# Sparse experts: four landings of token rows, padding stored later, first weights loaded during routing; dense experts: a third PSUM bank

## The diff under test

Sparse stages: the third landing is split in two (tiles 32 to 47 and 48 to 63), so the blocks start their landings at 0, 9, 25 and 41. GpSimd stores 64 tiles' rows at the head of the expert block where it stored 96, and the last 32 three at a time, one batch ahead of each block's result stores. The first four blocks' weights are loaded in the routing block. The eight stores of padding rows move from the end of the routing block to SyncE's program behind block 8. VectorE computes a fourth phase of the tables beside blocks 8 to 11. Dense stages: the two down banks become three, used in turn, and the transposes of the gates go through the bank of the transposes back (`out_ps`) instead of their own.

```diff
@@ dense @@
-        y_ps = [ps(f"y_ps{i}") for i in (0, 1)]
-        out_ps, gate_ps = ps("out_ps"), ps("gate_ps")
+        y_ps = [ps(f"y_ps{i}") for i in range(BANKS)]      # BANKS = 3
+        out_ps = ps("out_ps")
...
-                if c == 0 and at > 0:
-                    pe.wait_ge(y_gated, 2 * (PAIRS * g + p))
+                first = 2 * (PAIRS * g + p)
+                if c == 0 and first + 2 > BANKS:
+                    pe.wait_ge(y_gated, first + 2 - BANKS)
...
-                            last = nc.tensor.matmul(y_ps[half][out, :], down[inputs, p, square, :],
+                            last = nc.tensor.matmul(y_ps[(first + half) % BANKS][out, :], down[inputs, p, square, :],
...
                 if g > 0:
                     pe.wait_ge(x_added, g)
+                if g < 2:
+                    pe.wait_ge(gates_copied, g + 1)
@@ sparse @@
-LANDED = ((0, SPLIT), (SPLIT, 2 * SPLIT), (2 * SPLIT, TILES))
+LANDED = tuple((t0, t0 + SPLIT) for t0 in range(0, TILES, SPLIT))
...
-SPANS = ((0, 9), (9, 17), (17, 25), (25, 37), (37, 48), (48, 60), (60, ALL_SLOTS))
+SPANS = ((0, 9), (9, 17), (17, 25), (25, 33), (33, 41), (41, 51), (51, 61), (61, ALL_SLOTS))
@@ routing block, SyncE @@
-                sp.wait_ge(vec, k.at["ends"])
-                _, ends = nc.values_load_multi_w_load_instructions(
-                    pad_slot[0:1, :], engines=(mybir.EngineType.SP,), min_val=0, max_val=(ALL_BLOCKS - 1) * BLOCK,
-                    skip_runtime_bounds_check_because="a region holds every token and a block more")
-                for e in range(E):
-                    sp.dma_start(k.slots[bass.ds(ends[e], BLOCK), :].rearrange("(p j) c -> p (j c)", j=SUB),
-                                 pads[:, e, :, :].rearrange("p j c -> p (j c)")).then_inc(pads_stored, 16)
+                sp.wait_ge(tabled, 1)
+                for b, expert in enumerate(registers(block_expert, 0, WEIGHTS)):
+                    load_weights(sp, expert, b)
@@ expert block, SyncE @@
                     for b in range(first, end):
-                        if b == 0:
-                            load_x(places[0], 0)
-                        load_weights(experts[b - first], b)
-                        if b > 0:
-                            load_x(places[b - first], b)
+                        if b >= WEIGHTS:
+                            sp.wait_ge(down_done, b - WEIGHTS + 1)
+                            load_weights(sp, experts[b - first], b)
+                        load_x(places[b - first], b)
+                    if first == 0:
+                        store_pads()
@@ expert block, GpSimd @@
-                for i in (1, 2):
+                last = len(LANDED) - 1
+                for i in range(1, last):
                     for tile in range(*LANDED[i]):
                         for c in (0, 1):
                             store_row(i, c, tile)
+                to_store = [(c, tile) for tile in range(*LANDED[last]) for c in (0, 1)]
                 for b in range(SLOT_BLOCKS):
+                    for c, tile in to_store[3 * b:3 * b + 3]:
+                        store_row(last, c, tile)
                     pool.wait_ge(y_ready, b + 1)
@@ expert block, VectorE @@
-                    if b < 8:
+                    if b < 4 * (len(PHASES) - 1):
                         (count_blocks, take_blocks, table_experts, table_places)[b % 4](ch, 1 + b // 4)
```

More of the change, by code:

```diff
@@ L419, in moe_stage @@
     GATES = 3
+    BANKS = 3
     QUARTERS_OF = 4
@@ L529, in gate @@
                     target = total[:, :] if e == 0 else gated[:, half, :]
-                    nc.vector.scalar_tensor_tensor(target, y_ps[half][:, :], b2[:, e:e + 1],
+                    nc.vector.scalar_tensor_tensor(target, y_ps[(2 * n + half) % BANKS][:, :], b2[:, e:e + 1],
                                                    gates[:, n % GATES, half, :], ALU.add, ALU.mult).then_inc(y_gated, 1)
@@ L645, in turn_gates @@
                 if quarters[0] > 0:
-                    pe.wait_ge(gates_copied, 1)
+                    pe.wait_ge(x_added, 1)
+                else:
+                    pe.wait_ge(vec, k.at["b1"])
                 ordered = r.ordered[:, :, :, :, :].rearrange("p g h e i -> p (g h e i)")
                 for q in quarters:
-                    last = nc.tensor.transpose(gate_ps[:, q * P:(q + 1) * P], ordered[:, q * P:(q + 1) * P],
+                    last = nc.tensor.transpose(out_ps[:, q * P:(q + 1) * P], ordered[:, q * P:(q + 1) * P],
                                                k.ident[:, :])
@@ L720, in copy_rows @@
                 act.wait_ge(gates_turned, which)
-                nc.scalar.copy(rows_sb[:, columns], gate_ps[:, columns]).then_inc(gates_copied, 1)
+                nc.scalar.copy(rows_sb[:, columns], out_ps[:, columns]).then_inc(gates_copied, 1)
             for q in range(QUARTERS_OF):
@@ L769 @@
 ALL_SLOTS = 2 * TOKENS // BLOCK + SPARES
-PHASES = (FULL[0], FULL[1] - FULL[0], ALL_SLOTS - FULL[1])
-PHASE_AT = (0, FULL[0], FULL[1])
-SPANS = ((0, 9), (9, 17), (17, 25), (25, 37), (37, 48), (48, 60), (60, ALL_SLOTS))
+PHASE_AT = (0,) + FULL
+PHASES = tuple(b - a for a, b in zip(PHASE_AT, FULL + (ALL_SLOTS,)))
+NUMBERS = max(max(PHASES), REGION)
+SPANS = ((0, 9), (9, 17), (17, 25), (25, 33), (33, 41), (41, 51), (51, 61), (61, ALL_SLOTS))
 SPARE_AT = E * REGION
@@ L789, in const_columns @@
     at = 0
-    for n, width in (("order", E), ("tri", E * E), ("region", E), ("numbers", max(PHASES)),
+    for n, width in (("order", E), ("tri", E * E), ("region", E), ("numbers", NUMBERS),
                      ("token", TILES), ("pad_dest", PADS * SUB)):
@@ L806, in __init__ @@
         self.starts, self.passed = (sb(n, [P, E + 1]) for n in ("starts", "passed"))
-        self.wide = sb("wide", [P, E * max(PHASES)])
+        self.wide = sb("wide", [P, E * NUMBERS])
         self.weighed = sb("weighed", [P, E * max(PHASES)])
@@ L837, in sparse_stage @@
         pads = sb("pads", [P, PADS, SUB, ROW])
+        pad_slot = sb("pad_slot", [P, E], I32)
         t = TableMemory(sb)
+        w_loaded = [sem(f"{name}_w_loaded{i}") for i in range(WEIGHTS)]
+        weights_of = dram[f"{name}_weights"]
         vec, tabled = sem(f"{name}_vec"), sem(f"{name}_tabled")
@@ L889, in table_places, with registers, load_weights @@
                 .then_inc(tabled, 1)
+        def registers(table, first, count):
+            return nc.values_load_multi_w_load_instructions(
+                table[0:1, bass.ds(first, count)], engines=(mybir.EngineType.SP,), min_val=0,
+                max_val=E - 1 if table is block_expert else ALL_BLOCKS - 1,
+                skip_runtime_bounds_check_because="the table's entries lie in range by construction")[1]
+        def load_weights(sp, expert, b):
+            sp.dma_start(weights[:, b % WEIGHTS, :],
+                         weights_of[bass.ds(expert, 1), :, :].rearrange("e p c -> p (e c)"))\
+                .then_inc(w_loaded[b % WEIGHTS], 16)
         def store_row(h, c, tile):
@@ L909, in sparse_stage @@
             mean, var, root, rstd = (sbi(n, [P, TILES]) for n in ("mean", "var", "root", "rstd"))
-            pad_slot = sbi("pad_slot", [P, E], I32)
             r = RouteMemory(sbi)
@@ L1010, in place @@
                         ch.link(nc.vector.tensor_copy(pad_slot[:, :], t.ends[:, :]), "ends")
-                        ch.link(nc.vector.tensor_tensor(t.counts[:, 1, :], until[:, LANDED[1][1] - t0, :], region,
+                        for i in range(1, len(LANDED) - 1):
+                            ch.link(nc.vector.tensor_tensor(t.counts[:, i, :], until[:, LANDED[i][1] - t0, :], region,
+                                                            ALU.subtract))
+                        ch.link(nc.vector.tensor_tensor(t.counts[:, len(LANDED) - 1, :], t.ends[:, :], region,
                                                         ALU.subtract))
-                        ch.link(nc.vector.tensor_tensor(t.counts[:, 2, :], t.ends[:, :], region, ALU.subtract))
                 centre(0)
@@ L1190, in sparse_stage @@
             x_loaded = [sem(f"{name}_x_loaded{i}") for i in range(HELD)]
-            w_loaded = [sem(f"{name}_w_loaded{i}") for i in range(WEIGHTS)]
             y_stored = [sem(f"{name}_y_stored{i}") for i in range(HELD)]
@@ L1199, in sparse_stage @@
             OUT = slice(P, P + CH)
-            weights_of = dram[f"{name}_weights"]
             back = [source.rearrange("(p t) c -> p t c", p=P)
@@ L1212, in _ @@
             def _(sp):
[L1213 to L1217, removed]
                 def load_x(place, b):
@@ L1230, in load_x, with store_pads @@
                         .then_inc(x_loaded[b % HELD], 16)
[L1232 to L1237, removed]
+                def store_pads():
+                    _, ends = nc.values_load_multi_w_load_instructions(
+                        pad_slot[0:1, :], engines=(mybir.EngineType.SP,), min_val=0, max_val=(ALL_BLOCKS - 1) * BLOCK,
```

(6 more changed lines are left out.)

## What the kernel has to compute

```python
h = layernorm(x)
gate, expert = top_k(softmax(h @ router_w.T), 2)      # gates normalised over the two
for e in range(8):
    y_e = (silu(h @ w1[e].T) * (h @ w3[e].T)) @ w2[e].T    # 64 -> 682 -> 64
x = x + sum(gate[i] * y_expert[i] for i in (0, 1))
```

## The kernel as it stood

| | |
|---|---|
| median of 3 runs | 2137.9 us |
| the profiled execution, its own time | 2133.45 us |
| its span | 2131.6 us |
| TensorE busy (share of the span) | 1499.5 us (70%) |
| GpSimd busy | 593.4 us (28%) |
| expert block of `ffn2`: TensorE's first and last turn of rows | 1229.7 and 1542.5 us |
| TensorE busy between 1300 and 1400 us | 88.83 us, granted clock 0.95 |
| TensorE busy between 1340 and 1350 us | 0.00 us, granted clock 0.81, then 0.50 |
| the next five us, 1350 to 1355 | 4.42 us busy, granted clock 0.66 |
| TensorE busy between 1400 and 1500 us | 99.63 us, 2728 matmuls, granted clock 1.00 |

### One profiled run, no edit

One profiled execution on the slowest core, in us unless ns is written; L12 is line 12 of the kernel. 1 busy time (PEld: TensorE's weight loads), 2 busy tenths in 40 slices (PEclk: granted clock), 3 DMA queues, 4 the chain that ended last, 5 costly groups with the idle time before them and its releaser, 6 DMA issues. The chain is left out here.

```text
span 2131.6 us, 55344 instructions
## 1 busy us (share of the span) xinstructions
PE 1499.5 (70%) x23457; PEld 1014.4 (48%) x23457; DVE 1203.9 (56%) x2418; ACT 950.2 (45%) x1715; POOL 593.4 (28%) x591
## 2 busy tenths in 40 slices
PE   2699995996899973212231389799926546989993
PEld 2433332445333333101011378689926535878893
DVE  5663335756543346668888655455564175545554
ACT  2466663432666653235213245455513343545552
POOL 0100000001000000000000677776434046777742
PEclk8699997997899985555555589999968757999997
DMA  1222220001222210000000155455456304645554
GB/s 43 67 68 71 79 71 22 1 0 31 71 74 70 78 47 0 0 0 0 0 0 4 39 180 173 146 173 177 148 139 141 70 24 144 171 145 176 176 168 157
DMA packets 109206, 178.36 MB, mean 84 GB/s; under 512 B 38074, under 2 KB 66490, under 8 KB 108450
## 3 DMA queue, kind: packets, MB, share of 16 engines
q1 hardware_dynamic: 91682, 156.85, 26.1%
q0 software_dynamic: 17280, 17.99, 2.6%
HBM read 150.06 MB, written 24.70 MB: 82 GB/s over the span
## 5 line engine op out<-in xcount | busy, mean ns | idle before, releaser
L1295 PE MATMUL ffn_up_ps<-ffn_turned,ffn_weights 64*64 64x256 f32 (+1 forms) x6816 | 450.2, 366 | 5.5 <-DMA ffn_weights<-in_ffn_weights 3.0
L1405 DVE TENSOR_TENSOR ffn_hidden<-ffn_silu,ffn_up_ps 128x512 f32<-128x512 f32 (+1 forms) x426 | 273.3, 643 | 309.3 <-ACT ffn_silu L1376 301.9
L892 POOL DMA_INDIRECT slots<-ffn_rows,ffn_slot x256 | 254.6, 995 | 534.0 <-DVE ffn_slot L1005 386.0
L746 ACT ACTIVATE ffn_hidden<-ffn_up_ps,ffn_b 128x512 f32<-128x512 f32 x512 | 310.1, 688 | 158.3 <-PE ffn_up_ps L638 158.1
L1376 ACT ACTIVATE ffn_silu<-ffn_up_ps 128x512 f32<-128x512 f32 (+1 forms) x426 | 239.2, 562 | 247.4 <-PE ffn_up_ps L1295 242.0
L1265 POOL DMA_INDIRECT results<-ffn_yout,ffn_xin x284 | 272.0, 958 | 148.3 <-DVE ffn_yout L1391 74.5
L1295 PEld LDWEIGHTS ffn_up_ps<-ffn_turned,ffn_weights 64*64 64x64 f32 x6816 | 286.0, 135 | 32.7 <-issue 9.2
L638 PE MATMUL ffn_up_ps<-ffn_T,ffn_up_w 64*64 64x512 f32 x2048 | 255.6, 603 | 5.5 <-ACT ffn_hidden L746 5.5
L662 PE MATMUL ffn_y_ps<-ffn_hidden,ffn_down 64*64 64x512 f32 x2048 | 252.0, 603 | 6.5 <-DVE ffn_gated L530 6.0
L1310 PE MATMUL ffn_y_ps<-ffn_hidden,ffn_weights 64*64 64x128 f32 x5680 | 219.3, 270 | 0.1
L1310 PEld LDWEIGHTS ffn_y_ps<-ffn_hidden,ffn_weights 64*64 64x64 f32 x5680 | 199.5, 133 | 20.2 <-issue 0.9
(11 more groups left out here) (415 smaller groups left out, 2102.6 us busy)
## 6 DMA issues: line engine op xcount, KB each, us to landing
ffn_weights<-in_ffn_weights SPq DMA_DIRECT2D x142, 544.0 KB
ffn_gates<-gate_rows SPq DMA_DIRECT2D x128, 256.0 KB
ffn_xin<-slots SPq DMA_DIRECT2D x142, 66.0 KB
sht_mix<-in_sht_weights SPq DMA_DIRECT2D x8, 1024.0 KB, 8.5
results<-ffn_yout,ffn_xin POOLq DMA_INDIRECT x284
slots<-ffn_rows,ffn_slot POOLq DMA_INDIRECT x256, 2.2
D<-results SPq DMA_DIRECT2D x16, 256.0 KB, 5.3
ffn_second<-results SPq DMA_DIRECT2D x16, 256.0 KB, 5.7
```

The lines of the kernel that those rows point to most:

```text
L746: nc.scalar.activation(hidden[:, n % 2 * UNITS + j, :], up_ps[j][:, :], ACT.Gelu, bias=b1[:, bias_at:bias_at + 1], scale=1.0).then_inc(hid ...
L892: nc.gpsimd.indirect_dma_start(k.slots, bass.IndirectOffsetOnAxis(slot[c][:, tile:tile + 1], 0), rows[c][:, tile, :], None).then_inc(row_s ...
L1295: last = nc.tensor.matmul(up_ps[w][n % 2][out, at - first:at - first + width], weights[inputs, b % WEIGHTS, square * CH:(square + 1) * CH] ...
L1405: nc.vector.tensor_tensor(hidden[:, b % 2, first:end], silu[:, n % 2, 0:end - first], up_ps[1][n % 2][:, 0:end - first], ALU.mult).then_in ...
```

## On the chip

The kernel now needs 1.5% less time.

The kernel after took 2101.89 us (median of 4 runs, 2094.73 to 2110.33) beside 2133.49 us (4 runs) for the kernel before: 31.6 us less, a ratio of 0.985 with a 95% interval of 0.982 to 0.9879. The spans of the two profiled executions are 2094.8 and 2131.6 us, 36.8 us apart.

What follows compares the result with a forecast made beforehand. TensorE was taken to bound the expert block; 11 + 2 + 2.9 us in ffn2, 9.5 + 2 + 2.9 in ffn3 and 1.5 for the dense bank sum to 32 us: 2106 us, 8 in 10 between 2096 and 2120.

Steps and rivals of the forecast that it cites:

- stop before block 25: Sparse stages, third landing: with 64 stores sufficing, the wait goes, 11 and 9.5 us, plus 2 us a stage of restart.
- earlier hand-over: Barrier before the expert block: freed of SyncE's padding stores it falls about 2.9 us earlier in each sparse stage.
- third bank: Dense stages: relaxes one half of a pair's gating; at most 6.0 us in all, taken as 1.5 us.
- interleaved stores: Expert block: last 32 row stores, 6.3 us a block for 11 blocks, end near 1373 us, early enough for block 41.
- strongest way to end slower: Blocks 26 to 41: row stores hold back result stores, a new stop of some 20 us a stage, 2150 us; slower: 0.02.
- The place behind block 8: Expert block, near block 9: the wait for rows stays and grows by under 1 us, paced by GpSimd's 32 stores.

## Afterwards

### Why the total was right and two of its terms were not

The forecast was 2106 us, from 24.5 us for a stop before block 25, 5.8 us for an earlier hand-over and 1.5 us for the third bank. The kernel took 2101.89 us, 31.6 us less than before. One term was right. The misses of the other two, about 9.6 us each by the medians, nearly cancelled, and that was luck: nothing ties the one to the other.

Some words: a block is 256 token rows of one expert; the rows of a sparse stage (`ffn2`, `ffn3`) land in DRAM in groups, the landings, and a block is loaded when its landing is complete. The hand-over is the barrier of all engines between a stage's routing part and its expert part.

**The main cause: the stop before block 25 is gone (right).** The step was that 96 row stores of GpSimd, one every 1.26 us, end after TensorE has come to block 25, and that 64 don't; two stages would gain 11 and 9.5 us of waiting and 2 us each of restart at half clock. The stop is gone: with four landings alone the kernel ran in 2106.26 us beside 2129.04 us, 22.8 us faster (ratio 0.9893, 0.9852 to 0.9935), out of the 31.6 us, and its two expert parts were 10.7 and 11.1 us shorter. Blocks 24 and 25, which held 12.5 and 12.1 us over their undisturbed length in the two stages, run at 4.2 to 4.7 us a block in the kernel after, and TensorE is busy for all of 1340 to 1350 us at a granted clock of 1.00 (2.4 GHz), where it stood still and fell to 0.50 (1.2 GHz) before. The waits at that stop were 11.1 and 9.8 us, and the remaining 1.4 and 2.3 us stand in the restart at half clock. One sum in the step was off without harm: 64 stores of 1.26 us from 1226 us end near 1307 us, not 1304 us.

**The interleaved stores cost nothing (right).** Three row stores and two result stores a block were to take 6.3 us of GpSimd and still end before block 41's rows are fetched. In the kernel after the last row store of `ffn2` starts at 1358.1 us, 31 us ahead of the load of block 41's rows at 1389.0 us, and no block from 25 to 43 takes over 4.3 us in that stage. The strongest way to end slower, a new stop around blocks 26 to 41, did not come.

**The third bank (wrong, the largest miss).** The step read: "The dense bank can give at most 6.0 us in all". With the bank alone the kernel took 2117.95 us beside 2129.04 us, 11.1 us faster (ratio 0.9942, 0.9913 to 0.997), and each dense stage fell from about 245 to 238.5 us. The step took the idle column of the matmul group for a bound, and it isn't one. Before the change a pair's first down step started 1.88 us after the up step ahead of it and the other steps 1.72 to 1.74 us, with no idle time shown between them in the middle of a stage; VectorE's gating of two halves, 1.41 us, ended 0.14 us before the late step. The third bank takes the second half's gating out of the way, and all steps start at 1.72 us. The pair became 0.19 us shorter, 64 times. That the bank frees only one half of a pair's gating was rightly read; half was enough.

**The hand-over (wrong).** The step read: "Freed of them the barrier falls about 2.9 us earlier, and everything behind it moves by that". It took SyncE for what holds the barrier, as its padding stores ended behind GpSimd's last store. With the padding moved and the weights loaded early, and nothing else, the kernel took 2132.82 us beside 2129.04 us (ratio 1.0011, 0.9986 to 1.0036). GpSimd needs 4.56 us from its last row store ahead of the barrier to its first behind it with no padding in sight; before, with the padding, it was 4.93 and 5.91 us. So 0.4 and 1.3 us came free in place of 2.9 us a stage. GpSimd itself is what the barrier waits for: its DRAIN, the instruction at which it ends a block of instructions and which isn't counted as busy, ends 2.68 us behind its last store. In `ffn2` it came last even before the change (1225.13 us, SyncE's at 1225.07 us); only in `ffn3` did SyncE, by 1.4 us.

**The place behind block 8 (missed).** Block 9's wait for rows was forecast to grow by under 1 us. In `ffn2` it went from 0.9 us to none, though blocks 8 and 9 together became 0.9 us longer by an idle stretch whose cause the profile doesn't show. In `ffn3` it grew from 0.6 to 3.4 us, and with the restart at a granted clock of 0.50 the two blocks became 4.2 us longer. SyncE issues in order: the eight padding stores take it 5.0 us there, and block 9's weights go out 11.2 us after block 8's, and bunch up with the next ones ahead of the rows. With the padding put back to the routing block and all else as after, that wait in `ffn3` fell to 1.1 us, block 8 came down from 8.2 to 5.7 us, and the whole expert part of `ffn3` was 3.1 us shorter. That of `ffn2` was 2.4 us shorter too, but as no wait for rows stood there, this isn't shown to be the padding's. With the padding put back the kernel took 0.9824 of the kernel before (0.9779 to 0.987); that it beats the kernel after (0.985) the times alone don't show. With the padding moved and the weights loaded early, and nothing else, the wait grew in both stages, from 0.9 and 0.6 to 2.1 and 2.7 us.

**The sum.** The parts alone gave 22.8, 11.1 and minus 3.8 us, 30.1 us together, beside 31.6 us for the whole; the minus 3.8 us can't be told from nothing (the interval runs from 7.7 us slower to 3.0 us faster). The forecast's 32 us came from 24.5, 1.5 and 5.8 us.

**Open.** Why GpSimd's DRAIN ends 2.68 us behind the end of its last store was not tried, nor what the idle stretch of 1.66 us in `ffn2` is. SyncE needs 3.7 us more after the padding stores in `ffn3` (1778.65 + 4.97 = 1783.62 us) before block 9's weights go out at 1787.34 us; the trace fills them with two reads of the tables into registers:

```profile
L902 SPq TENSOR_LOAD <-ffn_block_place x1: 1796/1796/1796, 1783.7 to 1783.7; - x1
L902 SPq TENSOR_LOAD <-ffn_block_expert x1: 1672/1672/1672, 1785.5 to 1785.5; - x1
```

The change doesn't bring them: with the padding put back the same two took 1.68 and 1.72 us, and in the kernel before 1.72 and 1.69 us.

### What to carry to other kernels

Where a producer and a consumer run at fixed pitches, lay their times side by side (1.26 us a store, 4.2 us a block): the stop, its length and what removes it follow from the two lines, and so does whether the work that is put off gets in the way later. Measure TensorE from start to start and not by its idle column: compare the pitch of one step with that of its equal at another place of the loop, and a difference is a wait, even where the engine is shown busy throughout. Before work is moved from in front of a barrier, find the engine that reaches it last, and look at its barrier line as well as at its busy time; and before it is put into an in-order queue that feeds another engine, count what stands behind it there.

### What was not expected of the hardware

- TensorE lost 2.7% of a pair of steps in the dense stages (0.19 of 7.06 us, 12 us in all) while it was shown busy for 50.00 of 50 us: the dense stages show 456 matmuls in 50 us before and 468 after, both fully busy and both at a granted clock of 1.00.
- GpSimd took 4.55 to 4.57 us from store to store across a barrier in both sparse stages of the two kernels in which no padding stood before it, against 1.26 us within a block of instructions; 2.68 us of them are its DRAIN behind the end of the last store, the same in all four of these hand-overs.
- Eight stores of padding by SyncE at addresses from registers took 3.99 us to issue in the routing block and 4.97 to 5.37 us in the middle of the expert block, where weights and rows were being loaded too. There one of the eight took 1.70 and 1.31 us, the others 0.33 to 0.37 us.
- SyncE took 1.80 and 1.67 us to read 8 entries of each of two tables into registers, with nothing else issued meanwhile.
- A row store landed 2.2 us after its issue in the kernel before and 2.4 us in the kernel after (medians of the 64 stores of which the trace has the landing). The Trainium skill, "DMA: Bandwidth & Descriptors", section "Anatomy of one DMA — SWDGE (gpsimd) path", gives about 2.0 us of fixed cost and 436 GB/s for such a DMA. From these a store of 34 KB would land after 2.1 us, an estimate; the trace agrees within 0.3 us.
